# One core, a selective scan over 32 rows: ScalarE's order at the start of row 0, and the last row's gate, residual and store in halves on VectorE

## The chip, the core and the metric

The kernel runs on one core of a Trainium2 chip. The metric is the device time of one execution in microseconds, the median of several runs. The profile is of one further execution, whose own time is given beside its span.

## What is computed

`x` has 32 rows (sequences) of 512 tokens with 256 channels. Each row is normalised; two selective scans (forward and backward in time, 16 states for each channel) run over it; a feed-forward network (FFN) of one expert, chosen for the row by a small router from its last token, makes a gate; the result is added to the row.

```python
xn = _layernorm(x, axis=-1)
# _selective_scan, forward, and on x[:, ::-1] with its own weights:
delta, Bm, Cm = jnp.split(dbc, [DT_RANK, DT_RANK + D_STATE], axis=-1)
delta = jax.nn.softplus(jnp.einsum('blr,dr->bld', delta, dt_proj_w) + dt_proj_b)
deltaA = jnp.exp(delta[..., None] * A)
BX = delta[..., None] * Bm[:, :, None, :] * x[..., None]
_, hs = jax.lax.associative_scan(comb, (deltaA, BX), axis=1)
y = jnp.einsum('blds,bls->bld', hs, Cm) + Dp * x
# _L0_ffn_ref, with the row's expert:
h = jax.nn.gelu(jnp.einsum('bsh,bhf->bsf', hidden_states, w1) + b1[sel][:, None, :], approximate=False)
reasoned = jnp.einsum('bsf,bfh->bsh', h, w2) + b2[sel][:, None, :]
out = hidden_states + 0.3 * (reasoned @ Wo + bo)
# the block:
x = x + s * _silu(ffn_out)
```

## The kernel before

A tile has 128 partitions. Most large tiles are 128 x 1024 f32: two groups of 128 channels by 512 tokens, or four groups of 128 tokens by 256 channels. Each of the 32 rows takes 32 steps, one for each state of each direction. A step has a decay (an exponential of delta, on ScalarE), a driving term, a scan (VectorE, `scan`, L868), a product with C (`hc`, on VectorE in `times_c`, L847, or on GpSimd, L471) and an addition of that product into the sum `yps` by TensorE (L1105). In 18 of the steps GpSimd makes the driving term as `bx` = dx times a row of B (L483) and the decay goes to a bank of PSUM; in the 14 steps of `TURNED` (5, 6, 8, 9, 11, ...) ScalarE scales the turned `dxT` with a column of B into `dxb` (`scale_dx`, L597), TensorE turns that back into the bank (`turn_bx`, L1078), and the decay lies in SBUF as `decay_sb`.

The engines run without a scheduler: the order of the Python code is each engine's own order of instructions, and semaphores join the engines. Constants at the head of the function (`GELU`, `FFN_OUT_FIRST`, `SCALED_AT`, `AHEAD`, `DX_COPY` and others) say at which step of the 32 each side job stands. The preparation of row r+1 (normalisation, projections, softplus, `dx` and its turned copy) is spread over the steps of row r, and the FFN of row r reaches into row r's own first steps. For row 0 this preparation stands in straight code ahead of the loop, together with the products of all eight experts' second matrices with Wo, which go to a scratch tensor in HBM (`copy_w2o`, L680; stored by SyncE, L298) and are loaded back for the row's expert (`load_w2o`, L309).

At the end of that straight code stand, on ScalarE: the last two `copy_w2o`; `gelu(0)`, the Gelu of the FFN's hidden layer of row 0, with a table load on either side of it (L637, L763); and `copy_dxT(0, 0)` and `copy_dxT(0, 1)` (L587), which bring the first two quarters of the turned dx from the bank `fps` to SBUF. The loop's first steps then have, on ScalarE, `scale_dx(0, 0, 0)` for step 5 and the normalising constants of row 1 (`normalise_scale`, L547 to L553) at step 1, and `make_decay` of step 4 (L685) and the second `scale_dx` at step 2.

TensorE's straight code ends with `turn_dx(0, 0)` and `turn_dx(0, 1)` (L1007). Both write the bank `fps`, so the second waits until the first quarter has been copied. Behind them stands the loop: at step 0 the broadcast of C for state 1 (L1086), at steps 2 and 3 the FFN's second product (`ffn_out`, L1047 and L1049), which needs the Gelu and the expert's second matrix, for the first half of the tokens, and at steps 4 and 5 for the second half. VectorE takes each half out of `fps` with `gate_input` (L822), at steps 4 and 6 of row 0, between its scans.

At the end of each row VectorE multiplies `yps` by the gate into `og` (`output`, L840), GpSimd adds the residual `xres` (`residual`, L490), and SyncE stores `og` (`store`, L327). For rows 0 to 30 these stand within the next row's steps; for the last row, behind the loop.

Of the kernel before, what the change touches and what calls it, by code (L numbers as in the profile page):

```python
# [5 lines left out]
def mamba_moe_block(nc, x, xw_f, dtw_f, dtb_f, alog_f, d_f, xw_b, dtw_b, dtb_b, alog_b, d_b,  # L6
# [12 lines left out]
    ALU, ACT = mybir.AluOpType, mybir.ActivationFunctionType  # L19

    NB, T, D = x.shape
# [7 lines left out]
    STEPS = 2 * N  # L29
    UNITS = 13  # L30
    RING = 4
    DSLOTS = 2
# [17 lines left out]
    TURNED, SCALED_AT, TURN_LEAD = (5, 6, 8, 9, 11, 13, 14, 15, 22, 24, 26, 28, 29, 30), (1, 2, 3, 4, 5, 7, 9, 10, 17, 19, 21, 23, 24, 25), 3  # L50
# [18 lines left out]
    with ctx:  # L69
# [6 lines left out]
        def sem(name):  # L76
            return ctx.enter_context(nc.semaphore(name))
# [73 lines left out]
        zz = sb("zz", [P, C, D])  # L151
# [6 lines left out]
        xres = sb("xres", [P, C, D])  # L158
        og = sb("og", [P, C, D])
# [14 lines left out]
        yps = pb2("y", [P, C, D])  # L174
# [12 lines left out]
        s_x, s_xr, s_w1, s_w = sem("x_loaded"), sem("xres_loaded"), sem("expert_w1_loaded"), sem("expert_w2o_loaded")  # L187
# [21 lines left out]
        s_dxturn, s_dxT = sem("dx_turned"), sem("dx_tokens_copied")  # L209
        s_dxb, s_bxT = sem("dx_scaled"), sem("bx_turned")  # L210
        s_passed = sem("wait_passed")
        s_yg, s_out, s_store = sem("yg_done"), sem("out_done"), sem("stored")

        def wait(eng, s, value):
# [50 lines left out]
        def _(sp):  # L265
# [59 lines left out]
            def store(row):  # L325
                wait_alone(sp, s_out, row + 1)
                sp.dma_start(one(out_rows, row), og[:, :, :]).then_inc(s_store, 16)  # L327
# [93 lines left out]
                            load_x(row + 2)  # L421
                        move_bc(row + 1, 1 - par)
            rows(body)(sp)
            store(NB - 1)
            sp.wait_ge(s_store, 16 * NB)


        @block.gpsimd
        def _(pool):
# [57 lines left out]
            def residual(row):  # L487
                pool.wait_ge(s_yg, row + 1)
                pool.wait_ge(s_xr, row * 16 + 16)
                nc.gpsimd.tensor_tensor(og[:, :, :], og[:, :, :], xres[:, :, :], ALU.add).then_inc(s_out, 1)  # L490
# [41 lines left out]
                    if s == Y_RESIDUAL and not (isinstance(row, int) and row == 0):  # L532
                        residual(row - 1)
            rows(body)(pool)
            residual(NB - 1)


        @block.scalar
        def _(act):
# [44 lines left out]
            def copy_dxT(row, i):  # L584
                g, half = i // 2, i % 2
                act.wait_ge(s_dxturn, row * 4 + i + 1)
                A(dxT[:, g, 2 * half:2 * half + 2, :], fps[:, :].rearrange("p (c d) -> p c d", c=2), ACT.Copy).then_inc(s_dxT, 1)  # L587
# [47 lines left out]
            def gelu(row):  # L635
                act.wait_ge(s_hid, row * FT + FT)
                A(hT[:, :, :], hT[:, :, :], ACT.Gelu).then_inc(s_gelu, 1)  # L637
# [36 lines left out]
            def copy_w2o(e, h):  # L674

                a = e % 2
                if h == 0:
                    wait(act, s_w2st[a], e // 2 * 16)
                act.wait_ge(s_w2o, 2 * e + h + 1)
                A(w2o_st[a][:, 2 * h:2 * h + 2, :], w2o_ps[e][h][:, :].rearrange("p (j d) -> p j d", j=2),  # L680
                  ACT.Copy).then_inc(s_w2oc, 1)
# [77 lines left out]
            make_decay(0, 0, 3)  # L759
            copy_w2o(7, 0)  # L760
            copy_w2o(7, 1)
            gelu(0)
            act.preload_act_table_set(exp_ln)  # L763
            copy_dxT(0, 0)
            copy_dxT(0, 1)

            def body(row, par, last):
                for s in range(STEPS):
                    if s in AHEAD:
                        make_decay(row, par, AHEAD[s])  # L770
                    if s in AHEAD_NEXT and not last:
                        make_decay(row + 1, 1 - par, AHEAD_NEXT[s])
                    drain(row, par, s + STEPS)
                    if not last and s not in DX_COPY[:DT]:
                        drain(row + 1, 1 - par, s)
                    if s + DSLOTS < STEPS:
                        if row == 0 and s + DSLOTS < 4:
                            pass
                        elif s + DSLOTS not in AHEAD.values() and (row == 0 or s + DSLOTS not in AHEAD_NEXT.values()):
                            make_decay(row, par, s + DSLOTS)  # L780
                    elif not last:
                        make_decay(row + 1, 1 - par, s + DSLOTS - STEPS)
                    if not last and s in DX_COPY[:DT]:
                        drain(row + 1, 1 - par, s)
                    if s in SCALED_AT:
                        scale_dx(row, par, SCALED_AT.index(s))
                    front(row, par, s + STEPS)
                    if s == GELU:
                        silu(row)
                    if not last:  # L790
                        front(row + 1, 1 - par, s)
                    if s == GELU and not last:
                        act.preload_act_table_set(exp_ln)
# [4 lines left out]
        def _(dve):  # L798
            V = nc.vector
# [34 lines left out]
            def output(row):  # L834

                dve.wait_ge(s_red, row * STEPS + STEPS)
                dve.wait_ge(s_gate, row + 1)

                wait(dve, s_store, row * 16)
                V.tensor_tensor(og[:, :, :], yps[:, :, :], zz[:, :, :], ALU.mult).then_inc(s_yg, 1)  # L840
# [114 lines left out]
                        front(row + 1, 1 - par, s)  # L955
            rows(body)(dve)
            times_c(NB - 1, STEPS - 1)
            output(NB - 1)


        @block.tensor
# [295 lines left out]
```

## Time and profile before

| | us |
|---|---|
| median of 3 runs | 3113.33 (3111.51 to 3114.2) |
| the profiled execution | 3109.25 |
| its span, first to last instruction | 3107.4 |
| VectorE busy | 3021.9 |
| GpSimd busy | 3013.3 |
| ScalarE busy | 2940.2 |
| TensorE busy (matmul) | 2481.6 |

A row of a timeline gives the start in us from the span's start, the duration in us, the engine, the line of the code, the operation, the tiles written and read with their shapes, and in brackets how long the engine was idle just before and what ended that wait as far as the profile can tell. PE is TensorE, DVE VectorE, ACT ScalarE, POOL GpSimd and SPq the queue of SyncE, whose rows are the issuing of a DMA and not its transfer. Neighbouring instructions of one form are merged into one row, with their number behind an x.

### The profile page before, as it was taken

To read this page: it belongs to the slowest core of one execution; us is meant where nothing else is said; L and a number is where in the kernel's file an instruction comes from. 1 tells how busy PE (TensorE), PEld (TensorE's weight loads), DVE (VectorE), ACT (ScalarE), POOL (GpSimd) and SP (SyncE) were. 2 spreads that over 40 slices of the span, in tenths; PEclk is the share of its full clock that TensorE was granted. 3 is DMA by queue.
4 is the path that set the end of the run, shared out by engine and by line. 5 is a ranking of instruction groups with operands and counts; after the bars stand their busy time and mean duration, and the time that the engine had idled before them with its cause. 6 is when DMAs were issued, how large, how long until landed. Compare 5 with 4: busy or idle time off the path is not lost. (4 is left out here: it accounts for less than half of the span.)

```text
span 3107.4 us, 49213 instructions
## 1 busy us (share of the span) xinstructions
PE 2481.6 (80%) x15990; PEld 1965.3 (63%) x15990; DVE 3021.9 (97%) x1995; ACT 2940.2 (95%) x5242; POOL 3013.3 (97%) x1486
## 2 busy tenths in 40 slices
PE   8788877888878878778888788787788787887886
PEld 6666666666656666666666566666666666666665
DVE  4999999999999999999999999999999999999999
ACT  6899999999999999999999999999999999999995
POOL 3999999999999999999999999999999999999997
PEclk9999999999999999999999999999999999999998
DMA  6443334443334443344443344433444433444341
GB/s 208 121 141 125 125 108 130 141 134 117 122 122 129 143 125 122 114 127 139 134 125 123 113 131 144 128 116 121 122 140 136 125 122 109 131 144 131 108 122 55
DMA packets 258004, 394.17 MB, mean 127 GB/s; under 512 B 45003, under 2 KB 99028, under 8 KB 257748
## 3 DMA queue, kind: packets, MB, share of 16 engines
q1 hardware_dynamic: 257748, 391.03, 41.4%
q8 instruction: 127, 2.08, 0.3%
q14 instruction: 129, 1.06, 0.1%
HBM read 348.98 MB, written 25.18 MB: 120 GB/s over the span
## 5 line engine op out<-in xcount | busy, mean ns | idle before, releaser
L483 POOL TENSOR_TENSOR bx<-dx,b_sb 128x1024 f32<-128x1024 f32 x576 | 1360.9, 2383 | 0.9 <-PE y L1105 0.8
L868 DVE TENSOR_TENSOR_SCAN hs<-decay,bx 128x1024 f32<-128x1024 f32 x576 | 1310.2, 2279 | 15.4 <-POOL bx L483 5.3
L471 POOL TENSOR_TENSOR hc<-hs,c_sb 128x1024 f32<-128x1024 f32 x480 | 1133.6, 2371 | 22.7 <-DVE hs L868 21.0
L1105 PE MATMUL y<-ident,hc 128*128 128x128 f32 x8192 | 1068.3, 277 | 36.2 <-DVE hc L847 36.2
L1105 PEld LDWEIGHTS y<-ident,hc 128*128 128x128 f32 x8192 | 941.9, 143 | 148.7 <-DVE hc L847 106.2
L868 DVE TENSOR_TENSOR_SCAN hs<-decay_sb,decay 128x1024 f32<-128x1024 f32 x448 | 1005.6, 2268 | 11.7 <-issue 10.4
L685 ACT ACTIVATE decay<-delta,rate 128x512 f32<-128x512 f32 x1152 | 745.7, 684 | 41.1 <-DVE hs L868 36.6
L597 ACT ACTIVATE dxb<-dxT,btok 128x256 f32<-128x256 f32 x1792 | 759.2, 503 | 0.4 <-PE decay L1078 0.3
L1078 PE MATMUL decay<-ident,dxb 128*128 128x128 f32 x3584 | 477.2, 276 | 246.0 <-DVE hs L868 212.5
L847 DVE TENSOR_TENSOR hc<-hs,c 128x1024 f32<-128x1024 f32 x544 | 651.0, 1197 | 6.2 <-PE c L1086 5.5
L1078 PEld LDWEIGHTS decay<-ident,dxb 128*128 128x128 f32 x3584 | 396.5, 141 | 402.5 <-issue 258.9
L685 ACT ACTIVATE decay_sb<-delta,rate 128x512 f32<-128x512 f32 x896 | 588.8, 716 | 0.1
L1086 PE MATMUL c<-dbc,selector 128*128 128x512 f32 x544 | 271.3, 499 | 203.0 <-DVE hc L847 203.0
L1047 PE MATMUL front<-w2o_sb,hT 128*128 128x256 f32 x1024 | 297.3, 442 | 39.1 <-issue 39.1
L1031 PE MATMUL front<-xnT,w_sb 128*128 128x512 f32 x512 | 244.3, 599 | 41.6 <-ACT delta L610 41.5
L1047 PEld LDWEIGHTS front<-w2o_sb,hT 128*128 128x128 f32 x1024 | 218.0, 224 | 79.9 <-issue 48.2
L1086 PEld LDWEIGHTS c<-dbc,selector 128*128 128x128 f32 x544 | 105.7, 194 | 256.0 <-DVE hc L847 248.4
L458 POOL TENSOR_TENSOR lg<-lg,ex 128x1024 f32<-128x1024 f32 x64 | 152.0, 2375 | 29.3 <-ACT lg L627 29.0
L1031 PEld LDWEIGHTS front<-xnT,w_sb 128*128 128x128 f32 x512 | 87.3, 190 | 116.8 <-issue 61.2
L463 POOL TENSOR_TENSOR delta<-lg,delta 128x1024 f32<-128x1024 f32 x64 | 152.3, 2380 | 0.1
L448 POOL TENSOR_TENSOR dx<-delta,xnT 128x1024 f32<-128x1024 f32 x64 | 151.7, 2370 | 0.1
L587 ACT ACTIVATE dxT<-front 128x512 f32<-128x512 f32 x128 | 75.1, 587 | 33.6 <-PE front L1007 33.6
(128 smaller groups left out, 2037.6 us busy)
## 6 DMA issues: line engine op xcount, KB each, us to landing
b_sb<-b_scratch SPq DMA_DIRECT2D x576, 256.0 KB, 3.3
c_sb<-b_scratch SPq DMA_DIRECT2D x480, 256.0 KB, 3.6
xin<-in_L_attn_x_dram SPq DMA_DIRECT2D x32, 512.0 KB, 6.3
w_sb<-in_L_ffn_W_dram SPq DMA_DIRECT2D x32, 512.0 KB, 3.4
w2o_sb<-w2o_scratch SPq DMA_DIRECT2D x32, 512.0 KB
xres<-in_L_attn_x_dram SPq DMA_DIRECT2D x32, 512.0 KB, 5.4
out_dram<-og SPq DMA_DIRECT2D x32, 512.0 KB, 4.3
dbc<-high SPq DMA_DIRECT2D x64, 128.0 KB, 2.3
```

The lines of the kernel that those rows point to most:

```text
L463: nc.gpsimd.tensor_tensor(delta[:, g * (1 + par), :, :], lg[:, :, :], delta[:, g * (1 + par), :, :], ALU.add).then_inc(s_delta, 1)
L471: nc.gpsimd.tensor_tensor(hc[:, s % RING, :, :], hs[:, s % HSLOTS, :, :], c_sb[:, i % CRING, :].unsqueeze(1).broadcast_to([P, DT, T]), ALU ...
L483: nc.gpsimd.tensor_tensor(bx[:, i % RING, :, :], dx[:, g, :, :], b_sb[:, i % BRING, :].unsqueeze(1).broadcast_to([P, DT, T]), ALU.mult).th ...
L597: A(dxb[:, (row * NT + i) % XSLOTS, c, :], dxT[:, g, c, :], ACT.Copy, scale=btok[:, par, c, g, n:n + 1]).then_inc(s_dxb, 1)
L685: return A(to[:, k, :], delta[:, g * (1 + par), k, :], ACT.Exp, scale=rate[:, g, k, n:n + 1])
L847: V.tensor_tensor(hc[:, s % RING, :, :], hs[:, s % HSLOTS, :, :], cps[:, :].unsqueeze(1).broadcast_to([P, DT, T]), ALU.mult).then_inc(s_hc, 1)
L868: V.tensor_tensor_scan(hs[:, s % HSLOTS, :, :].rearrange("p k t -> p (k t)")[:, u], factor.rearrange("p k t -> p (k t)")[:, u], data.rearr ...
L1031: ins = M(fps[:, :], w1_sb[:, k, j * P:(j + 1) * P], xnT[:, par, k, :], start=(k == 0), stop=(k == DT - 1))
L1047: M(to, hT[:, j, c * P:(c + 1) * P], w2o_sb[:, j, :], start=(j == 0), stop=False)
L1078: ins = nc.tensor.transpose(dps[s % DSLOTS][:, k, c * P:(c + 1) * P], dxb[:, (row * NT + i) % XSLOTS, c, k * P:(k + 1) * P], ident[:, :])
L1086: M(cps[:, :], selector[:, N + n:N + n + 1].broadcast_to([P, P]), dbc[:, par, g, :], start=True, stop=True).then_inc(s_cps, 1)
L1105: ins = M(yps[:, c, k * P:(k + 1) * P], hc[:, s % RING, k, c * P:(c + 1) * P], ident[:, :], start=False, stop=(s == ADDED[-1]), is_transpo ...
```

## The change

Two places change. At the start, ScalarE makes the two copies of the turned dx, the decay of step 4 and the first group of scaled dx (for step 5) ahead of the Gelu instead of behind it; the loop leaves out that decay and that group for row 0. At the end, for the last row alone, VectorE multiplies and adds the residual itself, in two halves of two token groups each; GpSimd's last add is gone, and SyncE stores each half as soon as it is ready.

```diff
@@ SyncE, end
-            store(NB - 1)
-            sp.wait_ge(s_store, 16 * NB)
+            for h in range(2):
+                sp.wait_ge(s_out, NB + h)
+                sp.dma_start(out_rows[NB - 1][:, 2 * h:2 * h + 2, :], og[:, 2 * h:2 * h + 2, :]).then_inc(s_store, 16)
+            sp.wait_ge(s_store, 16 * (NB + 1))
@@ GpSimd, end
             rows(body)(pool)
-            residual(NB - 1)
@@ ScalarE, start
             copy_w2o(7, 1)
+            copy_dxT(0, 0)
+            copy_dxT(0, 1)
+            make_decay(0, 0, 4)
+            scale_dx(0, 0, 0)
             gelu(0)
             act.preload_act_table_set(exp_ln)
-            copy_dxT(0, 0)
-            copy_dxT(0, 1)
@@ ScalarE, loop
-                        if row == 0 and s + DSLOTS < 4:
+                        if row == 0 and s + DSLOTS < 5:
                             pass
...
-                    if s in SCALED_AT:
+                    if s in SCALED_AT and (row or s != SCALED_AT[0]):
                         scale_dx(row, par, SCALED_AT.index(s))
@@ VectorE, end
             times_c(NB - 1, STEPS - 1)
-            output(NB - 1)
+            dve.wait_ge(s_red, NB * STEPS)
+            dve.wait_ge(s_gate, NB)
+            dve.wait_ge(s_store, (NB - 1) * 16)
+            for h in range(2):
+                V.tensor_tensor(og[:, 2 * h:2 * h + 2, :], yps[:, 2 * h:2 * h + 2, :], zz[:, 2 * h:2 * h + 2, :], ALU.mult).then_inc(s_gated, 1)
+                dve.wait_ge(s_gated, h + 1)
+                dve.wait_ge(s_xr, NB * 16)
+                V.tensor_tensor(og[:, 2 * h:2 * h + 2, :], og[:, 2 * h:2 * h + 2, :], xres[:, 2 * h:2 * h + 2, :], ALU.add).then_inc(s_out, 1)
```

The built programs show the order. First ScalarE at the end of the straight code and in the loop's first steps of row 0, before (number, line, operation, what it writes and reads, and in brackets the semaphores that it waits for; `hT` the hidden layer, `dxb` the scaled dx, `lnv` to `rsq` the normalising constants of row 1):

```order
65 L637 ACT_TABLE_LOAD
66 L637 ACTIVATE hT<-hT 128x2048 [waits hidden_copied]
67 L763 ACT_TABLE_LOAD
68 L587 ACTIVATE dxT<-front 128x512 [waits dx_turned] x2
69 L597 ACTIVATE dxb<-dxT,btok 128x256 [waits dx_tokens_copied,b_tokens_copied]
70 L597 ACTIVATE dxb<-dxT,btok 128x256 x3
71 L547 ACTIVATE lnv<-mv,eps 128x4 [waits shift_done,mv_done]
72 L548 ACTIVATE nvar<-mv,half_eps 128x4
73 L549 ACTIVATE nmean<-mv 128x4
74 L551 ACTIVATE rs<-lnv 128x4 [waits ln_done]
75 L553 ACTIVATE rsq<-rs 128x4 [waits rs_done]
76 L685 ACTIVATE decay<-delta,rate 128x512 [waits scan_done,delta_cut]
```

and the same place with the change:

```order
65 L589 ACTIVATE dxT<-front 128x512 [waits dx_turned] x2
66 L687 ACTIVATE decay<-delta,rate 128x512 [waits scan_done,delta_cut]
67 L687 ACTIVATE decay<-delta,rate 128x512
68 L599 ACTIVATE dxb<-dxT,btok 128x256 [waits dx_tokens_copied,b_tokens_copied]
69 L599 ACTIVATE dxb<-dxT,btok 128x256 x3
70 L639 ACT_TABLE_LOAD
71 L639 ACTIVATE hT<-hT 128x2048 [waits hidden_copied]
72 L769 ACT_TABLE_LOAD
73 L549 ACTIVATE lnv<-mv,eps 128x4 [waits shift_done,mv_done]
74 L550 ACTIVATE nvar<-mv,half_eps 128x4
75 L551 ACTIVATE nmean<-mv 128x4
76 L553 ACTIVATE rs<-lnv 128x4 [waits ln_done]
```

The Gelu and its two table loads stand five rows further back, behind the two copies, the decay and the first four scalings; the decay has gone from its place behind the constants, and from the second group of scalings on, which follows there, the order is the same as before. Then VectorE's last products and what stands behind them, before:

```order
1756 L868 SCALAR_TENSOR_TENSOR hs<-decay_sb,decay 128x1024 [waits hc_pool_done,decay_turned_done,bx_turned]
1757 L847 TENSOR_TENSOR hc<-hs,c 128x1024 [waits sum_states_done,c_psum,scan_done]
1758 L868 SCALAR_TENSOR_TENSOR hs<-decay,bx 128x1024 [waits hc_pool_done,decay_done,bx_done]
1759 L847 TENSOR_TENSOR hc<-hs,c 128x1024 [waits sum_states_done,c_psum,scan_done] x2
1760 L840 TENSOR_TENSOR og<-y,zz 128x1024 [waits stored,gate_done,sum_states_done]
```

and with the change:

```order
1759 L851 TENSOR_TENSOR hc<-hs,c 128x1024 [waits sum_states_done,c_psum,scan_done] x2
1760 L966 TENSOR_TENSOR og<-y,zz 128x512 [waits stored,gate_done,sum_states_done]
1761 L969 TENSOR_TENSOR og<-og,xres 128x512 [waits xres_loaded,last_halves_gated]
1762 L966 TENSOR_TENSOR og<-y,zz 128x512
1763 L969 TENSOR_TENSOR og<-og,xres 128x512 [waits xres_loaded,last_halves_gated]
```

One operation over 1024 elements a partition has become four over 512, two of which wait for the product that stands just ahead of them (`last_halves_gated`).

## Rows read from the trace of the kernel before

**Rows 1.** The page: busy us of each engine (share of span) xinstructions

```profile
PE 2481.6 (80%) x15990; PEld 1965.3 (63%) x15990; DVE 3021.9 (97%) x1995; ACT 2940.2 (95%) x5242; POOL 3013.3 (97%) x1486
```

**Rows 2.** Waits of VectorE from 108 to 3090 us: total us, times, longest

```profile
DVE zz L822 <- PE front L1049: 8.1, 23, 0.5
```

**Rows 3.** Timeline of ScalarE, row 0: start us, us, engine line op out<-in [idle before]

```profile
63.40 1.28 ACT L637 ACT_TABLE_LOAD   x1
64.69 1.91 ACT L637 ACTIVATE hT<-hT 128x2048 f32<-128x2048 f32 x1
...
67.91 0.60 ACT L587 ACTIVATE dxT<-front 128x512 f32<-128x512 f32 x1
69.72 0.60 ACT L587 ACTIVATE dxT<-front 128x512 f32<-128x512 f32 x1 [1.21 <-PE front L1007]
...
72.02 0.28 ACT L547 ACTIVATE lnv<-mv,eps 128x4 f32<-128x4 f32 x1
...
72.82 1.29 ACT L685 ACTIVATE decay<-delta,rate 128x512 f32<-128x512 f32 x2
74.05 1.69 ACT L597 ACTIVATE dxb<-dxT,btok 128x256 f32<-128x256 f32 x4
```

**Rows 4.** Timeline of TensorE, row 0

```profile
62.58 0.60 PE L1007 MATMUL front<-ident,dx 128*128 128x128 f32 x4
68.56 1.12 PE L1007 MATMUL front<-ident,dx 128*128 128x128 f32 x4 [5.38 <-ACT dxT L587]
...
74.95 1.89 PE L1047 MATMUL front<-w2o_sb,hT 128*128 128x256 f32 x8
...
76.98 1.09 PE L1078 MATMUL decay<-ident,dxb 128*128 128x128 f32 x8
...
86.13 1.06 PE L1078 MATMUL decay<-ident,dxb 128*128 128x128 f32 x8 [1.36 <-ACT dxb L597]
```

**Rows 5.** Timeline of VectorE, row 0

```profile
62.42 2.28 DVE L868 TENSOR_TENSOR_SCAN hs<-decay,bx 128x1024 f32<-128x1024 f32 x1
70.21 1.22 DVE L847 TENSOR_TENSOR hc<-hs,c 128x1024 f32<-128x1024 f32 x1 [5.50 <-PE c L1086]
...
80.92 0.69 DVE L822 SCALAR_TENSOR_TENSOR zz<-front,xn 128x512 f32<-128x512 f32 x1 [3.32 <-PE front L1049]
81.53 4.45 DVE L868 TENSOR_TENSOR_SCAN hs<-decay_sb,decay 128x1024 f32<-128x1024 f32 x2
89.17 0.69 DVE L822 SCALAR_TENSOR_TENSOR zz<-front,xn 128x512 f32<-128x512 f32 x1 [3.19 <-PE front L1049]
```

**Rows 6.** Timeline of GpSimd, row 0

```profile
83.89 2.35 POOL L471 TENSOR_TENSOR hc<-hs,c_sb 128x1024 f32<-128x1024 f32 x1 [2.63 <-DVE hs L868]
...
92.14 2.36 POOL L471 TENSOR_TENSOR hc<-hs,c_sb 128x1024 f32<-128x1024 f32 x1 [3.58 <-DVE hs L868]
```

**Rows 7.** Windows: us, busy us of PE PEld DVE ACT POOL, granted clock, DMA share, GB/s

```profile
89.80:108.00 18.20, 13.87 (x96) 12.30 (x97) 16.98 (x11) 15.79 (x32) 15.86 (x8) 0.91 0.49 145
68.50:71.60 3.10, 3.04 (x13) 2.94 (x14) 1.39 (x2) 1.80 (x5) 0.00 (x0) 0.50 0.85 221
92.20:95.50 3.30, 3.29 (x16) 3.30 (x17) 3.30 (x3) 2.66 (x6) 3.30 (x2) 0.50 0.92 286
```

**Rows 8.** Timeline of SyncE's queue, row 0

```profile
67.48 0.36 SPq L309 DMA_DIRECT2D w2o_sb<-w2o_scratch  x1
```

**Rows 9.** Timeline of the end, all engines

```profile
3100.35 1.22 DVE L840 TENSOR_TENSOR og<-y,zz 128x1024 f32<-128x1024 f32 x1 [1.19 <-PE y L1105]
3101.65 2.34 POOL L490 TENSOR_TENSOR og<-og,xres 128x1024 f32<-128x1024 f32 x1 [12.65 <-DVE og L840]
3104.08 0.39 SPq L327 DMA_DIRECT2D out_dram<-og  x1
```

**Rows 10.** DMA issues to 120 us, and the last: xcount, KB each, us to landing

```profile
b_scratch<-projected SPq DMA_DIRECT2D x4, 64.0 KB, 1.9
...
out_dram<-og SPq DMA_DIRECT2D x1, 512.0 KB, 3.0
```

More of the change, by code:

```diff
@@ L211, in mamba_moe_block @@
         s_passed = sem("wait_passed")
+        s_gated = sem("last_halves_gated")
         s_yg, s_out, s_store = sem("yg_done"), sem("out_done"), sem("stored")
```

## The prediction

> **What bounds the kernel now.** I read the page's totals first, then what VectorE waits for over rows 1 to 31, then the timelines of row 0 and of the end, engine by engine. VectorE is busy for 3021.9 of the 3107.4 us, and GpSimd for about as long [rows 1]. From 108 us on, VectorE's longest kind of wait for another engine comes to 8.1 us in 23 waits over some thirty rows of the batch [rows 2]: between the first row and the last result there is next to nothing to win, and what the change leaves alone there will stay. The whole effect must come from row 0, ahead of about 108 us, and from the last 7 us.
>
> In row 0, ScalarE goes from 63.40 to 67.91 through a table load, the Gelu (64.69 to 66.60) and a second table load, 4.51 us, and only then copies the first half of the turned dx; the second half follows at 69.72 after 1.21 us idle for TensorE [rows 3]. TensorE stands still for 5.38 us until that first copy [rows 4], because its second transpose of dx shares the bank that the copy empties, and the broadcast of C for state 1 stands behind it. So VectorE's product at 70.21 comes 5.50 us late [rows 5]. But VectorE then waits twice more, 3.32 us at 80.92 and 3.19 us at 89.17, for the two halves of the FFN's output [rows 5]; I call these gate 1 and gate 2. What VectorE wins ahead of gate 1 it only hands to gate 1, unless gate 1 itself comes earlier. That is the point on which the head of the kernel rests.
>
> At the end the product of y and the gate runs on VectorE from 3100.35 to 3101.57, GpSimd adds the residual until 3103.99, the store of 512 KB is issued at 3104.08 [rows 9] and lands 3.0 us later [rows 10], at 3107.08; the span ends at 3107.4.
>
> **The head, step by step.** The change removes no work from ScalarE; it puts 2 copies, 2 decay activations and 4 scalings ahead of the Gelu. The first copy can start at 63.40, where the table load stood, since TensorE's first transpose ended at 62.58 + 0.60 = 63.18 [rows 4]. It ends at 64.00; TensorE starts 0.05 later as before (68.51 to 68.56). That transpose took 1.12 us at 68.56, at a granted clock of 0.50, and 0.60 at 62.58 at full clock [rows 4, 7]. With a pause of under 1 us instead of 5.38 I take 0.60. The second copy then starts at 64.69. From the start of that copy to the end of the first four scalings was 2.30 us (69.72 to 72.02), a pair of decays takes 1.23 (72.82 to 74.05) [rows 3]; the decay's own wait, for the third scan, is over at 62.42 + 2.28 = 64.70 [rows 5]. So the first table load starts at 64.69 + 2.30 + 1.23 = 68.22, the Gelu ends 3.20 later at 71.42 (before: 66.60), and the normalising constants of row 1 start at 68.22 + 4.51 = 72.73 instead of 72.02. They take 0.80, and the second group of scalings starts at 73.53 instead of 74.05: 0.52 earlier, ending at 75.22 instead of 75.74. With 1.12 for the transpose it would be as before.
>
> Who waits now? VectorE's product moves from 70.21 to about 65.2, behind scan 2, and so do the scans behind it; the third decay pair is made by 66.9, ahead of need. All of that ends at gate 1. TensorE's way to gate 1 is: the first FFN product (74.95, until 76.98), the transposes of the second scaled dx (76.98), an addition of a state, the second FFN product, and VectorE's gate at 80.92 [rows 4, 5]. Before, the scalings were ready at 75.74 and TensorE, late itself, came to them at 76.98. Now the first FFN product needs the Gelu (71.42) and the expert's second matrix, 512 KB issued at 67.48 [rows 8]; a transfer of that size took 3.0 us where nothing else ran [rows 10], so 70.5 or somewhat later, and not after 74.95, when TensorE used it. From 71.5 the product, 2.03 us, ends at 73.5, and TensorE waits for the scalings: 75.22 + 0.05 = 75.27 instead of 76.98. From there to gate 1 is the same work, 3.94 us: **gate 1 at 79.21, 1.71 us earlier**. A matrix that lands as late as 73.2 changes nothing.
>
> Behind gate 1, two scans end at 85.98 and TensorE's next transposes start 0.15 later, at 86.13 [rows 4, 5]; the way to gate 2 hangs on them, so gate 2 moves by the same 1.71. GpSimd's constants come 0.71 later, since ScalarE reaches them later; it has 2.63 us of slack in front of its product at 83.89, which waits for a scan that moves 1.71 forward, and another wait of 3.58 at 92.14 [rows 6]. With gate 2 the loads of row 1's expert (SyncE waits for it) and the normalisation on ScalarE move as well, so all engines start the steady part 1.71 us earlier, and nothing there is tied to absolute time. Head: **-1.7 us**. Bounds: 0, if TensorE loses as much again on its way; -2.9, if the 1.22 us that VectorE is idle between 89.80 and 108 (16.98 busy of 18.20 [rows 7]) go too.
>
> **The tail.** VectorE does four operations of 128x512 in the place of one of 128x1024 and GpSimd's. One of that size took 0.69 [rows 5], against 1.22 for the whole [rows 9]; half of 1.22 is 0.61, and I take 0.69, the measured one. An add of two SBUF operands of that size does not occur; the nearest row is the same one, 0.69, so four make 2.76. The two adds wait for VectorE's own product; the nearest handover, VectorE to GpSimd, cost 0.08 [rows 9]; I take 0.04 each, between nothing and that. The last add ends at 3100.35 + 2.84 = 3103.19, 0.80 earlier than 3103.99. GpSimd's add was covered by nothing there, and VectorE has nothing behind. The first half's store is issued near 3101.9 and its 0.39 us on SyncE are over long before the second's. The last store has 256 KB: a write to HBM of 64 KB landed in 1.9, the one of 512 KB in 3.0 [rows 10]; in proportion 2.4, saving 0.6. Tail: **-1.4 us**, from -0.6 (four of 0.69 with 0.08 twice, and 3.0 for the store) to -2.3 (four of 0.61, and 1.9). The edits on SyncE and GpSimd cost nothing else: no wait is added ahead of another row's work.
>
> The page "DMA: Bandwidth & Descriptors" of the Trainium skill, in its section on the anatomy of one DMA, puts about 2.0 us fixed on every DMA plus its bytes at 436 GB/s (a fit for the path through GpSimd), which speaks against cutting a store in two. By that estimate the 512 KB cost 3.2 and a half 2.6, so the saving would still be 0.6 if the two overlap; paid one behind the other it is a rival, below.
>
> **Sum.** -1.7 - 1.4 = -3.1 us: the profiled execution, 3109.25 us with 1.85 outside its span, would come to 3106.1. The three timed runs lie above it (median 3113.33, from 3111.51 to 3114.2), so for the median I forecast 3113.3 - 3.1 = **3110.2 us**. About 0.2%, 6.2 us, is what a measurement of this kernel can tell from no change; the forecast is half of it.
>
> **The rivals.**
> *The head gives nothing, the tail does* (3111.9). TensorE gets two new pauses, one until the Gelu's end and one of 1.8 us from 73.5 to 75.27. After pauses of 5.38 and 2.9 us its clock was at 0.50 for the next 3.1 to 3.3 us [rows 4, 7]; after the one of 1.36 at 86.13 eight transposes took 1.06, so it did not fall [rows 4]. My pauses are nearer to 1.36, but there are two in a row. One low stretch of 3.3 us inside the way to gate 1 costs half of it, some 1.7, which is the whole gain.
> *Slower* (3117.1): the same mechanism, but the clock stays at half over both ways to the gates, 3.94 and 3.0 us of work (86.13 to 89.17), which then take 6.9 longer: -3.1 + 6.9 = +3.8. It decides from 3.1 us lost, that is from 6.2 us at the lower level (1.2 GHz) inside these ways; the low stretches here were half as long.
> *Stores one behind the other* (3111.8). If the second store begins only when the first has landed, 3101.9 + 2.4 + 2.4 = 3106.7, against 3107.1, and with 3.0 each 3107.9: the tail lies between -0.4 and +0.8, the whole near -1.5. Against it: between 68.50 and 71.60, where SyncE issues loads of row 0 one after another, the DMA engines are busy for 0.85 of the time [rows 7], which leaves no room for a landing between each two.
> *More* (3109.0): the small waits up to 108 us go as well, 1.2 more.
> That the order does not change as said I rule out: the instructions stand as the section on the change shows.
>
> **How the numbers follow.** Forecast 0.56, head lost 0.2, more 0.13, stores in series 0.07, slower 0.04. The range of the forecast alone, by the bounds of its two terms and a scatter of about 1 us in a median of three, is 3108.5 to 3111.8; taking in the head lost, the stores and the upper case it is 3107.5 to 3113.3. Faster by over 0.2% needs -6.2 us, beyond both lower bounds together (-5.2), so it takes scatter as well: 0.06. Slower by over 0.2% needs more than the slower rival's 3.8: 0.03. Within: 0.91.
>
> **What would show it.** In the changed profile: the two dx copies at 63.4 and 64.7 and the table load near 68.2 on ScalarE; TensorE without the pause of 5.38; VectorE's product of state 1 near 65.2; gate 1 near 79.2 and gate 2 near 87.5; a granted clock of 1.00 between 72 and 80. At the end four VectorE operations of 0.69 in about 2.8 us and a span that ends some 3.2 to 3.5 us after the last of them. I am wrong if gate 1 stays at 80.9 although the copies came early, if the clock reads 0.50 there, or if the distance from the last add to the end of the span has not shrunk.

## The result, and the profile after

The changed kernel takes 3108.12 us (median of 20 runs, 3106.28 to 3109.69), the kernel before 3113.03 (20 runs, 3108.96 to 3114.7): 4.9 us less, a ratio of 0.9984 with an interval from 0.9978 to 0.9990, which is 3.1 to 6.8 us. It is faster, by under 0.2%, and by more than the 3.1 us that the sum gave: 3108.12 lies below the narrower range of the prediction (3108.5 to 3111.8) and inside the wider one (3107.5 to 3113.3).

The profiled execution of the changed kernel took 3109.26 us, as long as the profiled one of before (3109.25). That is mostly the start's doing: TensorE's first transpose of dx, which the change does not touch, stands at 65.87 us here and at 62.58 before [rows 4], 3.29 later; the rows between the second gate and the end took another 0.36 longer, as the table below shows. So the two profiles are compared from that transpose on. ScalarE's timeline of row 0, after (start, duration, engine, line, operation):

```profile
66.57 0.59 ACT L589 ACTIVATE dxT<-front 128x512 f32<-128x512 f32 x1
67.91 0.60 ACT L589 ACTIVATE dxT<-front 128x512 f32<-128x512 f32 x1 [0.75 <-PE front L1018]
...
71.34 1.28 ACT L639 ACT_TABLE_LOAD   x1
72.63 1.91 ACT L639 ACTIVATE hT<-hT 128x2048 f32<-128x2048 f32 x1
...
76.68 1.69 ACT L599 ACTIVATE dxb<-dxT,btok 128x256 f32<-128x256 f32 x4
```

Both copies stand ahead of the Gelu now, the second 1.34 us behind the first, and the first table load moved back to 71.34. Less 3.29, these rows stand at 63.28, 64.62, 68.05 and, the second scalings, 73.39; the prediction had 63.40, 64.69, 68.22 and 73.53. TensorE's timeline of the same stretch:

```profile
65.87 0.60 PE L1018 MATMUL front<-ident,dx 128*128 128x128 f32 x4
67.21 0.66 PE L1018 MATMUL front<-ident,dx 128*128 128x128 f32 x4 [0.74 <-ACT dxT L589]
...
74.64 3.52 PE L1058 MATMUL front<-w2o_sb,hT 128*128 128x256 f32 x8 [1.80 <-ACT hT L639]
...
78.42 1.09 PE L1089 MATMUL decay<-ident,dxb 128*128 128x128 f32 x8
```

The pause of 5.38 us ahead of the second transpose [rows 4] is 0.74, and the transpose takes 0.66 and not 1.12. But the first FFN product, at 74.64, takes 3.52 us where it took 1.89, and then no idle time is shown ahead of the transposes at 78.42, although I had forecast 1.8 us of it. The window over that product shows why (us, busy us of PE, PEld, DVE, ACT, POOL, granted clock, DMA share, GB/s):

```profile
74.60:78.40 3.80, 3.73 (x9) 2.62 (x9) 0.32 (x1) 3.76 (x11) 1.10 (x5) 0.58 0.91 240
```

The clock was granted at 0.58 of its full 2.4 GHz there, so it was mostly at the lower level, 1.2 GHz. The product and its bias end at 78.37; the second scalings end at 76.68 + 1.69 = 78.37 too. The slow product used up TensorE's spare time and not a tenth more. VectorE's timeline of the same row:

```profile
68.21 1.22 DVE L851 TENSOR_TENSOR hc<-hs,c 128x1024 f32<-128x1024 f32 x1 [0.21 <-PE c L1097]
...
82.36 0.69 DVE L826 SCALAR_TENSOR_TENSOR zz<-front,xn 128x512 f32<-128x512 f32 x1 [7.44 <-PE front L1060]
...
90.61 0.69 DVE L826 SCALAR_TENSOR_TENSOR zz<-front,xn 128x512 f32<-128x512 f32 x1 [3.19 <-PE front L1060]
```

The product of state 1 waits 0.21 us instead of 5.50 [rows 5]; ahead of gate 1 VectorE now waits 7.44, the hand-over that the prediction described, and ahead of gate 2 the same 3.19 as before. Less 3.29, the gates stand at 79.07 and 87.32; before, at 80.92 and 89.17 [rows 5]: 1.85 earlier each. The end on VectorE and SyncE, from the timeline of all engines:

```profile
3102.15 0.69 DVE L966 TENSOR_TENSOR og<-y,zz 128x512 f32<-128x512 f32 x1 [1.19 <-PE y L1116]
3102.88 0.69 DVE L969 TENSOR_TENSOR og<-og,xres 128x512 f32<-128x512 f32 x1
3103.49 0.68 DVE L966 TENSOR_TENSOR og<-y,zz 128x512 f32<-128x512 f32 x1
3103.60 1.71 SPq L427 DMA_DIRECT2D out_dram<-og  x2
3104.20 0.69 DVE L969 TENSOR_TENSOR og<-og,xres 128x512 f32<-128x512 f32 x1
```

and the store, by issues (count, KB, us to landing):

```profile
out_dram<-og SPq DMA_DIRECT2D x2, 256.0 KB, 2.1
```

The four halves take 0.69 each and hand over to each other in 0.04; the second product even starts 0.08 ahead of the end of the add before it. The last add ends at 3104.89, 2.74 us behind the first product's start (before: 3.64, from 3100.35 to 3103.99 [rows 9]), and half a store lands in 2.1 us, not in the 2.4 that I took.

### The profile page after: what moved, and what is told of

It reads as the page before. It is cut to its first block and busy times, and to the rows that moved or that the text cites. A ratio compares the mean times of both kernels' runs of the same rounds, so it can differ in the third digit from the quotient of the medians.

```text
span 3107.5 us, 49216 instructions
## 1 busy us (share of the span) xinstructions
PE 2484.7 (80%) x15990; PEld 1967.3 (63%) x15990; DVE 3023.2 (97%) x1998; ACT 2939.8 (95%) x5242; POOL 3012.1 (97%) x1485
## 5 line engine op out<-in xcount | busy, mean ns | idle before, releaser
L474 POOL TENSOR_TENSOR hc<-hs,c_sb 128x1024 f32<-128x1024 f32 x480 | 1135.8, 2377 | 19.5 <-DVE hs L872 18.5
```

What stands on the lines that cost most here:

```text
L474: nc.gpsimd.tensor_tensor(hc[:, s % RING, :, :], hs[:, s % HSLOTS, :, :], c_sb[:, i % CRING, :].unsqueeze(1).broadcast_to([P, DT, T]), ALU ...
```

## The experiments

All figures of a profile below are distances in us inside one execution, worked out as this table's head says: T is the start of TensorE's first transpose of dx, gate 1 and gate 2 are the two `zz` rows of VectorE in row 0, P is VectorE's last product with the gate (or its first half), and the end is the end of the span, which is read to 0.1 us.

| kernel | T | gate 1 - T | gate 2 - gate 1 | P - gate 2 | end - P |
|---|---|---|---|---|---|
| before | 62.58 | 18.34 | 8.25 | 3011.18 | 7.05 |
| before again (e3) | 65.11 | 18.99 | 8.26 | 3011.88 | 7.06 |
| before, third (e10) | 64.28 | 18.81 | 8.25 | 3011.67 | 7.09 |
| before, fourth (e11) | 66.24 | 19.78 | 8.25 | 3010.90 | 7.13 |
| new end only (e2) | 62.74 | 18.20 | 8.25 | 3011.02 | 5.29 |
| before, ten products (e5) | 63.64 | 20.66 | 8.25 | 3012.71 | 7.04 |
| before, clock kept (e9) | 62.92 | 17.68 | 8.25 | 3011.50 | 7.05 |
| copies only (e4) | 64.41 | 17.48 | 8.25 | 3011.24 | 5.32 |
| new order only (e1) | 63.78 | 16.49 | 8.25 | 3011.20 | 7.08 |
| the change | 65.87 | 16.49 | 8.25 | 3011.54 | 5.35 |
| the change again (e12) | 63.10 | 16.49 | 8.26 | 3010.91 | 5.34 |
| the change, one store (e6) | 65.02 | 16.49 | 8.25 | 3011.33 | 6.11 |
| second scalings (e7) | 63.24 | 16.48 | 8.25 | 3010.91 | 5.32 |
| both gates (e8) | 62.81 | 14.82 | 5.59 | 3011.39 | 5.39 |

**Each half of the change alone, and the kernel before against itself.** The two profiles above gave 1.85 us for the head and 1.70 for the end, 3.55 together, where the runs gave 4.9. Either part could hide the rest, or the start. e1 undoes the end:

```diff
-            for h in range(2):
-                V.tensor_tensor(og[:, 2 * h:2 * h + 2, :], yps[:, 2 * h:2 * h + 2, :], ...
...
+            output(NB - 1)
```

(GpSimd's last add and SyncE's single store are back as well.)

> Only the new order of ScalarE in row 0; the last row ends as before. Theory A (the change is two separate savings, as the two profiles give them when each is counted from TensorE's first transpose of dx: gate 1 earlier by 1.85 us, the end by 1.70): 1.7 to 1.9 us below the kernel before, ratio about 0.9994. Theory B (the head saves more than gate 1 shows, because rows 1 to 31 then run closer): 3 us or more, ratio 0.9990 or below. In its profile gate 1 stands some 16.5 us behind TensorE's first transpose of dx (before: 80.92 - 62.58 = 18.34), and the last store ends 7.05 us behind the start of the last product with the gate.

e2 undoes the head:

```diff
-            copy_dxT(0, 0)
-            copy_dxT(0, 1)
-            make_decay(0, 0, 4)
-            scale_dx(0, 0, 0)
             gelu(0)
             act.preload_act_table_set(exp_ln)
+            copy_dxT(0, 0)
+            copy_dxT(0, 1)
```

> Only the new end; row 0 as before. Theory A: 1.6 to 1.8 us below the kernel before, ratio about 0.9995, with 5.3 us from the start of the first half product to the end of the span, and gate 1 18.3 us behind TensorE's first transpose of dx. Theory B: the same here, as it puts the rest into the head. Theory C (the end saves more in unprofiled executions): 3 us or more.

and e3 is the kernel before, unchanged:

> The kernel before against itself: how far two sets of runs of one program lie apart. Theory A, with part of the measured 4.9 us being the start (in the two profiles TensorE's first transpose of dx stands at 62.58 and at 65.87 us, by when a weight landed): the ratio may be off 1 by up to 0.0004, and this profile has its start at another place than 62.58. Theories B and C: ratio within 0.0002 of 1.

Against 3112.52 us for the kernel before in the same set, e1 took 3109.36 (ratio 0.9993, from 0.9984 to 1.0002), e2 3110.12 (0.9994, from 0.9985 to 1.0003) and e3 3112.09 (0.9999, from 0.9990 to 1.0008). The medians lie 3.2 and 2.4 us below, 5.6 together, but each interval is over 5 us wide and takes in the theories A and B (the ratios and intervals are those of the comparison on the same chip, and differ a little from the quotient of the medians): the runs cannot tell 1.85 from 3.2. The profiles can. e1's gate 1 is at 16.49 exactly as with the whole change, and from gate 2 to P it takes 3011.20 us, before 3011.18, so the rows behind the head do not run closer, as theory B had it. e2's end is at 5.29, so the halves do not act on each other. Theory C speaks of executions without a profile; e2's runs, whose interval reaches from 0.9 us slower to 4.7 us faster, neither show nor exclude it. What neither theory had foreseen is e3: the same program, and gate 1 comes 18.99 us behind T, not 18.34.

**Is it the pause's length or the clock behind it?** Between the second transpose and gate 1 the kernel before keeps TensorE busy without a gap. The windows of that stretch in four executions of it (columns as in the window above), the first from the trace that the prediction read:

```profile
68.56:80.92 12.36, 12.36 (x77) 10.98 (x77) 6.82 (x4) 11.08 (x28) 7.47 (x7) 0.87 0.90 283
```

the same windows of the second profile (e3):

```profile
71.09:84.10 13.01, 13.01 (x77) 11.63 (x77) 6.82 (x4) 11.73 (x29) 7.81 (x7) 0.83 0.92 280
```

For the third (e10) the expectation was

> A third profile of the kernel before. Theory (executions of the old order differ in how long TensorE's clock stays low behind the pause): gate 1 between 18.2 and 19.1 us behind the first transpose, at 18.9 or more if the execution's mean clock is 0.959 and near 18.3 if it is 0.961; the first transpose anywhere between 62.5 and 66, as it follows a weight's landing. Rival (18.99 was a stray): 18.2 to 18.4 at any clock.

and its windows show:

```profile
70.26:83.09 12.83, 12.83 (x77) 11.45 (x78) 6.83 (x5) 11.56 (x29) 7.79 (x7) 0.84 0.92 281
```

For the fourth (e11):

> A fourth profile of the kernel before, with the same expectations as the third: the gate 1 distance tied to the mean clock of the execution (theory), or 18.2 to 18.4 at any clock (rival).

its windows:

```profile
72.22:86.02 13.80, 13.80 (x77) 12.42 (x78) 6.83 (x5) 12.52 (x30) 7.78 (x7) 0.78 0.88 265
```

In each, busy time equals the window and the count of matmuls is 77: the work is the same, the time is 12.36, 12.83, 13.01 and 13.80 us, and the granted clock 0.87, 0.84, 0.83 and 0.78. With two levels of the clock, the time at the lower one is twice the missing share: 3.2, 4.1, 4.4 and 6.1 us. Against the first, 0.9, 1.2 and 2.9 us more of it lengthen the stretch by 0.47, 0.65 and 1.44, half of it each time, as half the clock must. So behind one and the same pause of 5.38 us the low stretch has another length in each execution, and gate 1 follows it. The rival that 18.99 was a stray is out. The tie to the mean clock of the whole execution that I expected is not there either: e11, with the latest gate 1, has 0.962, and its 19.78 lies beyond the 18.2 to 19.1 that I expected. The page "TensorE: Matmul & The Clock Gate" of the Trainium skill, in Part 1, says that the reduced clock is the state without activity, that activity lifts it, and that the moment varies by some 500 ns either way from run to run; these four rows vary too, and by more, from 3.2 to 6.1 us.

To take the clock away and leave the order, e5 and e9 let TensorE multiply into the bank of C during the pause (the results are overwritten by the next broadcast; the added wait lets VectorE use what the bank held before):

```diff
             turn_dx(0, 0, False)
+            pe.wait_ge(s_hc, 1)
+            for i in range(10):
+                M(cps[:, :], wx[:, 0, :], xnT[:, 0, 0, :], start=True, stop=True)
             turn_dx(0, 1, False)
```

> The kernel before, with ten more products of TensorE (their results are overwritten) between the two transposes of dx, where it stood still for 5.38 us. It tells the order apart from the clock. If the pause costs by the clock as well as by the order (my theory now, since one more profile of the kernel before had a longer low stretch and gate 1 at 18.99 behind the first transpose instead of 18.34): granted clock 1.00 there, and gate 1 about 17.3 to 17.6 us behind the first transpose, 0.7 to 1 us earlier than 18.34, still 0.8 us or more later than with the change (16.49). Rival (only the order counts): gate 1 at 18.2 to 18.4 as before. Other rival (only the clock counts): 16.5.

e5 did not do what it was made for. TensorE's timeline of e5:

```profile
64.08 8.75 PE L1211 MATMUL c<-xnT,wx 128*128 128x512 f32 x20
72.66 0.60 PE L1007 MATMUL front<-ident,dx 128*128 128x128 f32 x4
```

Each product counts twice, and the ten run past the first dx copy: ScalarE had emptied the bank by 68.97 + 0.60 = 69.57, and TensorE comes to the second transpose only at 72.66. Gate 1 is at 20.66, and the time is 3113.52 against 3112.53 (1.0004, from 0.9994 to 1.0013). One part of it can be used all the same: from the second transpose to gate 1, at a granted clock of 1.00, it takes 84.30 - 72.66 = 11.64 us, less than in any of the four windows above. e9 has `range(5)`:

> The kernel before with five products of TensorE in its pause, not ten: each counts twice at 0.44 us, so ten outlasted the Gelu and its table loads by 3.7 us. Five take 4.4 us and end ahead of the first dx copy. Theory (the pause costs by order and by clock): granted clock 1.00 from 60 to 90 us, second transpose 5.0 to 5.5 us behind the end of the first as before, and from the start of the second transpose to gate 1 11.4 to 11.7 us, against 12.36 in the first profile of the kernel before and 13.01 in the second; gate 1 17.3 to 17.6 us behind the first transpose; the time 1 to 1.5 us below the kernel before. Rival (the clock there costs nothing): 12.3 or more, and no change in the time.

TensorE's timeline of e9:

```profile
63.35 4.46 PE L1211 MATMUL c<-xnT,wx 128*128 128x512 f32 x10
68.90 0.66 PE L1007 MATMUL front<-ident,dx 128*128 128x128 f32 x4 [1.09 <-ACT dxT L587]
```

and its windows from the second transpose to gate 1:

```profile
68.90:80.60 11.70, 11.30 (x77) 9.53 (x78) 6.83 (x5) 10.88 (x27) 7.27 (x7) 1.00 0.99 294
```

Here the five end ahead of the copy, the transpose waits for ScalarE as before, and the clock is 1.00 throughout. The stretch to gate 1 takes 11.70 us, of which TensorE is now idle for 0.40, and gate 1 stands at 17.68 (expected 17.3 to 17.6). The time is 3110.13 against 3113.10 (0.9993, from 0.9983 to 1.0002), which does not exclude that nothing changed; the profile decides. So with its order unchanged the kernel before gains 0.5 to 2.1 us at gate 1 if TensorE's clock is held up, and the new order gains another 17.68 - 16.49 = 1.19. The rival that the clock costs nothing is out, and so is the one that it is all.

The second profile of the change, to see whether its own pauses cost:

> A second profile of the change. Theory: gate 1 at 16.49 us behind the first transpose again, whether or not the clock falls in its new pauses, as TensorE has slack ahead of the second scalings; 5.3 us from the first half product to the end; the first transpose anywhere between 62.5 and 66. Rival (the new pauses cost in some executions): gate 1 at 17 us or more.

TensorE's timeline of e12:

```profile
71.87 1.97 PE L1058 MATMUL front<-w2o_sb,hT 128*128 128x256 f32 x8 [1.80 <-ACT hT L639]
...
75.65 1.09 PE L1089 MATMUL decay<-ident,dxb 128*128 128x128 f32 x8 [1.60 <-ACT dxb L599]
```

This time the first FFN product ran at full speed (1.97), and TensorE then stood 1.60 us idle until the scalings came. Gate 1 is at 16.49 in both: it hangs on the second scalings. The low clock can follow the new pauses, and in the order of the change it did not matter, as the product still ended no later than the scalings.

**Do the decay and the first scalings matter, or only the copies?** e4 keeps the new end and the copies and leaves the rest in the loop:

```diff
             copy_dxT(0, 0)
             copy_dxT(0, 1)
-            make_decay(0, 0, 4)
-            scale_dx(0, 0, 0)
             gelu(0)
```

> The new end, and of the new order in row 0 only the two copies ahead of the Gelu; the decay of step 4 and the first scalings stay in the loop. ScalarE does the same work up to the second scalings in either order, so by my account of gate 1 (it hangs on the second scalings) gate 1 is as early as with the whole change: some 16.5 us behind the first transpose, and the time is that of the change, 3.3 to 4.9 us below the kernel before. Rival (the scalings ahead of the Gelu matter, as TensorE reaches the first FFN product later without them): gate 1 0.5 us or more later than with the change.

My account said that it would make no difference; the rival was right. TensorE's timeline of e4:

```profile
73.34 1.97 PE L1087 MATMUL decay<-ident,dxb 128*128 128x128 f32 x8 [3.38 <-ACT dxb L599]
75.10 2.38 PE L1056 MATMUL front<-w2o_sb,hT 128*128 128x256 f32 x8
```

and gate 1 in VectorE's:

```profile
81.89 0.69 DVE L824 SCALAR_TENSOR_TENSOR zz<-front,xn 128x512 f32<-128x512 f32 x1 [3.12 <-PE front L1058]
```

The first scalings come behind both table loads, TensorE waits 3.38 us for them, and both the transposes (1.97 for eight) and the FFN product (2.38) fall into a low stretch; the product ends behind the second scalings, and gate 1 comes at 17.48, 0.99 later than with the change. The time, 3109.12 against 3112.52 (0.9990, from 0.9981 to 0.9999), does not tell it from the change.

The order alone does not make this 0.99, though. ScalarE's second scalings in e4:

```profile
75.22 1.69 ACT L599 ACTIVATE dxb<-dxT,btok 128x256 f32<-128x256 f32 x4
```

They end at 76.91, 12.50 us behind T, just as with the change. From the start of the first transposes to the end of the product's bias TensorE took 77.70 - 73.34 = 4.36 us here, at granted clocks of 0.50 and then 0.81, and 76.47 - 73.46 = 3.01 at 1.00 in e9. An estimate from these two: at full clock TensorE would have been through at 76.35, ahead of the scalings, and gate 1 would have stood near 16.5. So what the decay and the first scalings ahead of the Gelu are worth hangs on the clock behind the pause that they fill; how often it falls there, one profile does not show.

**What is half a store worth?** e6 stores once, behind both adds:

```diff
-            for h in range(2):
-                sp.wait_ge(s_out, NB + h)
-                sp.dma_start(out_rows[NB - 1][:, 2 * h:2 * h + 2, :], ...
+            sp.wait_ge(s_out, NB + 1)
+            sp.dma_start(out_rows[NB - 1], og[:, :, :]).then_inc(s_store, 16)
...
```

> The whole change, but with one store of 512 KB behind both adds. If the store's halving is worth what my sum said (0.6 us, by a landing of 2.4 instead of 3.0): the end of the span stands 5.9 to 6.1 us behind the start of the first half product, against 5.35 with two stores and 7.05 before. Rival (stores run one behind the other, so halving wins nothing): 5.35.

The end of e6 in the timeline:

```profile
3101.09 0.69 DVE L965 TENSOR_TENSOR og<-y,zz 128x512 f32<-128x512 f32 x1 [1.19 <-PE y L1115]
...
3103.14 0.69 DVE L968 TENSOR_TENSOR og<-og,xres 128x512 f32<-128x512 f32 x1
3103.87 0.39 SPq L426 DMA_DIRECT2D out_dram<-og  x1
```

and its store among the DMA issues:

```profile
out_dram<-og SPq DMA_DIRECT2D x1, 512.0 KB, 2.9
```

The adds end as with the change, the store of 512 KB lands in 2.9, and the end stands 6.11 us behind P. Of the 1.7 us at the end, VectorE's halves bring 7.05 - 6.11 = 0.94 and the cut store 6.11 - 5.35 = 0.76. Stores one behind the other are refuted by this. The time is 3108.97 against 3112.53 (0.9987, from 0.9977 to 0.9996).

**Can the gates come earlier still?** If gate 1 hangs on the second scalings, moving them up must move it. e7 puts them right behind the Gelu:

```diff
             gelu(0)
+            scale_dx(0, 0, 1)
             act.preload_act_table_set(exp_ln)
...
-                    if s in SCALED_AT and (row or s != SCALED_AT[0]):
+                    if s in SCALED_AT and (row or s not in SCALED_AT[:2]):
```

> The change, and the second group of scalings moved as well, from behind the second table load and the constants of row 1 to right behind the Gelu. My account (with the change gate 1 hangs on the second scalings, which are ready 12.5 us behind the first transpose, and nothing else of that moment is late): the scalings are ready at about 10.4, TensorE goes on as soon as the first FFN product is through (10.8, or 12.3 with a low clock), and gate 1 comes at 14.8 to 16.3 us instead of 16.49; gate 2 follows by the same amount; 0.3 to 1.7 us off the time of the change. Rival (gate 1 hangs on the Gelu and the FFN product): gate 1 stays at 16.4 to 16.5.

ScalarE's second scalings and TensorE's timeline of e7:

```profile
71.82 1.69 ACT L599 ACTIVATE dxb<-dxT,btok 128x256 f32<-128x256 f32 x4
...
72.01 3.62 PE L1059 MATMUL front<-w2o_sb,hT 128*128 128x256 f32 x8 [1.81 <-ACT hT L639]
...
75.78 1.09 PE L1090 MATMUL decay<-ident,dxb 128*128 128x128 f32 x8
```

The scalings are ready at 73.51, 10.27 us behind T (expected about 10.4). But in the profiled execution the product fell into a low stretch (3.62 us, granted clock 0.56 from 72.00 to 75.80), and gate 1 stayed at 16.48, the number of the rival: without slack, the clock decides. The runs gave 3106.80 against 3112.53 (0.9982, from 0.9973 to 0.9991), which does not tell e7 from the change. e8 has e7's order and moves TensorE's last FFN product of row 0 from step 5 to step 4, ahead of transposes that wait for a scan:

```diff
-    FFN_OUT_FIRST, GATE_FIRST = (34, 34, 35, 35, 36, 36, 37, 37), (36, 38)
+    FFN_OUT_FIRST, GATE_FIRST = (34, 34, 35, 35, 36, 36, 36, 36), (36, 38)
```

> The version of the run with the second scalings moved, and TensorE's last part of the FFN's second product in row 0 one step earlier, ahead of the transposes that wait for the scan of step 6. If gate 2 hangs on those transposes, as I read the profile (VectorE idle 3.19 us ahead of it in every run so far), gate 2 comes 5.1 to 5.4 us behind gate 1 instead of 8.25, and the time falls by another 2.5 to 3.1 us: 7 to 10 us below the kernel before, ratio 0.9968 to 0.9978. Rival (the next step's driving term or decay is not ready, so the idle time moves behind gate 2): gate 2 early, but 2 us or more of new idle time on VectorE between it and the low part of row 1's projection, and the time that of the run beside it.

TensorE's timeline of e8:

```profile
71.58 1.97 PE L1059 MATMUL front<-w2o_sb,hT 128*128 128x256 f32 x8 [1.80 <-ACT hT L639]
...
73.68 1.09 PE L1090 MATMUL decay<-ident,dxb 128*128 128x128 f32 x8
...
80.97 1.99 PE L1059 MATMUL front<-w2o_sb,hT 128*128 128x256 f32 x8
```

and VectorE's, with both gates:

```profile
77.63 0.69 DVE L827 SCALAR_TENSOR_TENSOR zz<-front,xn 128x512 f32<-128x512 f32 x1 [5.77 <-PE front L1061]
...
83.22 0.69 DVE L827 SCALAR_TENSOR_TENSOR zz<-front,xn 128x512 f32<-128x512 f32 x1 [0.53 <-PE front L1061]
83.82 2.28 DVE L873 TENSOR_TENSOR_SCAN hs<-decay,bx 128x1024 f32<-128x1024 f32 x1
```

In this execution the clock stayed up, the product took 1.97, the transposes followed at once, and gate 1 came at 14.82, as e7 had been meant to; up to there the two have the same order, so the difference of 1.66 us is the clock's. The last product runs at 80.97 beside VectorE's scans, VectorE waits 0.53 us instead of 3.19, and gate 2 follows gate 1 after 5.59 (expected 5.1 to 5.4); no idle time takes the place of the old behind it. e8 takes 3102.88 us (7 runs) against 3112.53: 0.9971, from 0.9960 to 0.9982, the fastest version of all. Its 9.7 us lie within its forecast of 7 to 10, and its median is 3.9 us below e7's, where 2.5 to 3.1 were expected. How often the clock stays up in this order, one profile does not show.

## Why the prediction was right, and where it was not

**Where the effect lies**: right. Row 0 and the end hold all that the profiles show; from gate 2 to P every kernel takes 3010.9 to 3011.9 us, with no order between old and new, but for e5 with its 3012.7, which was not followed up.

**The way to gate 1**: right but for one step. TensorE's first FFN product, forecast at some 2.0 us from 71.5 with 1.8 us idle behind it, took 3.52 in the first profile, without the idle time; it is the second scalings that set the end, so nothing followed from it. The copies, the table load, the second scalings and both gates of the changed kernel stand within 0.2 us of the forecast places once T is taken off, and gate 2 keeps its distance. That the decay and the first scalings were only along for the ride is not something the prediction said, but I concluded it from its account, and e4's profile went against it: they keep TensorE from a pause of 3.38 us, and so from the low clock that followed it there.

**The size of the head** is the term that failed. The -1.7 us set the new gate 1, which I worked out, against one old gate 1, which I read: 18.34 us behind T. That execution was one of the better ones. In the five profiles with the old order the distance is 18.20 to 19.78, on average 18.82, since the low stretch behind the pause varies; with the new order it is 16.49 in all four. The head is worth 1.7 to 3.3 us, on average 2.3. That the first pair of profiles gave 1.85, so near to the forecast, came from comparing with that same execution.

**The clock**: wrong in its price. I wrote that a low stretch in the new pauses would cost 1.7 us, the whole gain, and forecast 1.00 between 72 and 80 us; a reading of 0.50 there was to be a sign that I was wrong. The low stretch came in the first profile of the change (0.58) and cost nothing, as the FFN product had just that much time to spare; in e7, where the spare time was gone, it took what e7 should have gained. The clock's real part lay on the other side: it made the old order dear. One reading was off too: the pause ahead of the second low stretch of the kernel before, at 92.2 us, is 3.07 us in the timeline, not 2.9; nothing hangs on it.

**The end**: right in kind, mis-sized by 0.3. The adds brought 0.94 for my 0.80, in part since the halves overlap by 0.08, and the cut store 0.76 for 0.6: it landed in 2.1 us. The estimate of 2.6 for half a store, from the Trainium skill's page "DMA: Bandwidth & Descriptors" (the anatomy of one DMA), was further off than the 2.4 in proportion between two rows of the trace.

**The sum**: 2.3 + 1.7 = 4.0 us from the profiles, against 4.9 from the runs, whose interval begins at 3.1. 4.0 lies inside that interval, so what is left, 0.9, may be scatter; it is not settled. T itself moves between 62.58 and 66.24 us over all these executions, with averages of 63.93 (seven with the old order) and 64.03 (seven with the new), so it shows no effect of the change but a scatter four times as large as what is left. Neither more nor slower, the outer rivals, came about as a mechanism. The number of *more*, 3109.0, lies nearer to the measured 3108.12 than the forecast's 3110.2 does, but the small waits that it wanted to go are still there: in the 18.20 us from 91.24 us on, the same place behind gate 2 as in rows 7, VectorE is busy for 16.94 us, and for 16.98 before.

## What to carry to other kernels

A wait that a change removes must be followed to the next place where the same engine waits for something that does not move; here VectorE's 5.5 us became 7.44 at the gate, and the gain was only what the way to the gate had gained. Before a cost is priced from one trace, ask whether it is the same in every execution: a stretch that hangs on TensorE's clock is not, and two or three profiles of the unchanged kernel would have shown it. And once a first wait has gone, look at the next in line by name: moving one product a step forward on TensorE brought gate 2 2.66 us closer to gate 1 in the profile, where the whole change brought some 4.0.

## What the runs showed of the hardware that was not expected

Behind an unchanged pause of 5.38 us TensorE's clock stayed low for 3.2 to 6.1 us of the following work, from execution to execution of one program. A low clock followed shorter pauses too: behind pauses of 0.35 and 1.80 us, the FFN product took 3.52 us in one execution of the change and 1.97 in another, at granted clocks of 0.58 and 1.00. And the start of the program moves the whole of row 0 by up to 3.7 us from execution to execution (T from 62.58 to 66.24), next to a spread of 5.7 us between the 20 runs of the kernel before. The traces say where this arises, and not yet why. In all 14 profiles T stands 46.2 to 47.0 us behind TensorE's first eight products of `decay_sb` with `hc` in one row, and these start anywhere between 16.4 and 19.5. In the first profiles of the kernel before and of the change they start at 16.40 and 19.10, and the sixteen such products ahead of them took 3.62 and 5.06 us, although the granted clock of 8 to 20 us reads 1.00 in both. The landing of a weight, to which two expectations put T down, moves TensorE's first product with it only from 8.19 to 8.25 between these two, and from 8.16 to 9.10 over all 14.
